# A Soft MoE layer with its logits kept in SBUF, a dispatch softmax by blocks of 512 columns, and combine transposes between output products

## The edit

The logits of all eight token tiles stay in SBUF as `comb`, in natural orientation, and each later becomes its own combine weights and then its own transposes; `combT`, `dwork` and the three-row ring are gone. The dispatch softmax goes by 32 blocks (units) of 512 columns: VectorE subtracts the maximum straight from PSUM into `disp`, and sum and inverse of a unit come one unit later; the multiplication by the inverse is GpSimd's alone. For five of the eight token tiles the combine exponential goes slot by slot on ScalarE, with the negated maximum as bias and the sum from its accumulator; the other three keep a whole-row subtraction, exponential and reduction. Eight slot tiles, not four, are summed early, and for four more all but the last token tile. Combine transposes leave the first stage: those of tiles 0 to 3 stand between the slot tiles 8 to 14 of the second stage, those of 4 to 7 behind the first four output tiles. The output products are one fp32 product per place instead of three of fp32r parts, and nothing is split. Slot statistics go by pairs. The first expert weights have buffers of their own and are loaded from the start.

```diff
-    LR = 3
-    WS = 4
-    DE = 3 * NE // 8
-    EARLY = 4
+    WS = 3
+    NU = LB * TT
+    EB = NE // LB
+    EARLY = 8
+    PAIRS = ST // 2
+    RING = 3
+    SLOTWISE = 5
+    PER_STEP = 4
+    FIRST_SLOTS = 7
...
+        comb = sb("comb", [P, TT, SL])
         phiT = sb("phiT", [P, DH, SL])
+        hT = sb("h3T", [P, DH, B * S])
+        w_more = sb("w_more", [P, WS - 1, SL])
...
+        psL, psT, psE, psC = bank[0:4], bank[4:6], bank[6:8], bank[0:2]
+        psY = bank[2:8] + bank[0:2]
...
+        def turned_at(s):
+            return s // 2 - 4 if s >= 8 and s % 2 == 0 else None
+        def slots_at(s):
+            return 8 if s < 4 else 4
...
+            for k in range(WS - 1):
+                load(k)
...
+            def divide_dispatch(u):
+                t, cols = unit(u)
+                pool.wait_ge(dinv_v, u + 1)
+                part = by_expert(disp[:, t, cols])
+                nc.gpsimd.tensor_tensor(part, part, dinv[:, u % LB, :].unsqueeze(2).broadcast_to([P, EB, NS]),
+                                        ALU.mult).then_inc(dmul_g, 1)
+            def subtract_combine(c):
+                pool.wait_ge(cneg_v, c + 1)
+                row = by_expert(comb[:, c, :])
+                nc.gpsimd.tensor_tensor(row, row, cneg[:, c, :].unsqueeze(1).broadcast_to([P, NE, NS]), ALU.add).then_inc(csub_g, 1)
+            def divide_combine(c, k):
+                pool.wait_ge(cinv_v, c + 1)
+                part = by_expert(comb[:, c, k * 512:(k + 1) * 512])
+                nc.gpsimd.tensor_tensor(part, part, cinv[:, c, :].unsqueeze(1).broadcast_to([P, EB, NS]),
+                                        ALU.mult).then_inc(cmul_g, 1)
...
+            for u in range(NU):
+                divide_dispatch(u)
+                if u in (17, 18, 19, 20, 25, 26, 27, 28):
+                    divide_combine(u // 8 - 2, (u - 1) % 4)
+            for q in range(5):
+                input_scale(q)
+            divide_all(2)
+            subtract_combine(SLOTWISE)
+            subtract_combine(SLOTWISE + 1)
+            divide_all(3)
+            input_scale(5)
+            subtract_combine(SLOTWISE + 2)
+            input_scale(6)
+            input_scale(7)
+            divide_all(4)
+            for c in range(SLOTWISE, TT):
+                divide_all(c)
...
+            def logit(u):
+                t, cols = unit(u)
+                at_least(pe, dsub_v, u - 3)
+                nc.tensor.matmul(psL[u % 4][:], ones[0:96, :], phib[0:96, cols], start=True, stop=False)
+                for c in range(DH):
+                    last = nc.tensor.matmul(psL[u % 4][:], hT[:, c, t * P:(t + 1) * P], phiT[:, c, cols],
+                                            start=False, stop=c == DH - 1)
+                last.then_inc(L_mm, 1)
...
+            def slot_inputs(s, first, end):
+                for t in range(first, end):
+                    pe.wait_ge(dmul_g, LB * t + s // 4 + 1)
+                    last = nc.tensor.matmul(psX(s), disp[:, t, s * P:(s + 1) * P], h_nat[:, t, :],
+                                            start=t == 0 and s % 2 == 0, stop=t == TT - 1, skip_group_check=True)
+                if end == TT:
+                    last.then_inc(xs_mm, 1)
...
+            def transpose_combine(c):
                 for k in range(LB):
+                    pe.wait_ge(cmul_g, LB * c + k + 1)
+                    at_least(pe, cT_a, LB * c + k - 1)
                     for j in range(4):
                         last = nc.tensor.transpose(psC[k % 2][:, j * P:(j + 1) * P],
+                                                   comb[:, c, (4 * k + j) * P:(4 * k + j + 1) * P], ident[:])
                     last.then_inc(cT_mm, 1)
...
+            for u in range(NU):
+                logit(u)
+                if u >= 2 * LB:
+                    for s in range(2 * (u % LB), 2 * (u % LB) + 2):
+                        early_inputs(u // LB - 2, s)
+            for s in range(EARLY):
+                early_inputs(TT - 2, s)
+            for s in range(EARLY, EARLY + 4):
+                pe.wait_ge(dsub_v, NU - LB + 1 + (s - EARLY) // 2)
+                slot_inputs(s, 0, TT - 1)
+            for s in range(EARLY):
+                last = early_inputs(TT - 1, s)
+            last.then_inc(xs_mm, EARLY)
+            for s in range(EARLY, EARLY + 4):
+                slot_inputs(s, TT - 1, TT)
+            pe.wait_ge(dsub_v, NU)
             for s in range(ST):
+                if s == 0:
+                    pe.wait_ge(clip_v, 4)
                 transpose_inputs(s)
+                if EARLY + 4 + s < ST:
+                    slot_inputs(EARLY + 4 + s, 0, TT)
+                c = turned_at(s)
+                if c is not None:
+                    if c == 0:
+                        pe.wait_ge(clip_v, EARLY + 4)
+                    transpose_combine(c)
+                if s == 1:
+                    pe.wait_ge(clip_v, EARLY)
                 if s:
                     experts(s - 1)
             experts(ST - 1)
+            pe.wait_ge(clip_v, ST)
             for t in range(TT):
+                pe.wait_ge(cT_a, LB * (TT if t >= TT - 2 else t + 1))
                 for s in range(ST):
+                    if t == 0:
+                        pe.wait_ge(mixed_v, s + 1)
                     if t == 1 and s == 0:
                         pe.wait_ge(mixed_v, ST)
-                    hi, lo = comb_hi[:, t, s * P:(s + 1) * P], comb_lo[:, s, t * P:(t + 1) * P]
-                    nc.tensor.matmul(psY[t][:, 0:HID], hi, mixed_hi[:, s, :], start=s == 0, stop=False)
-                    nc.tensor.matmul(psY[t][:, 0:HID], hi, mixed_lo[:, s, :], start=False, stop=False)
-                    last = nc.tensor.matmul(psY[t][:, 0:HID], lo, mixed_hi[:, s, :], start=False, stop=s == ST - 1)
+                    last = nc.tensor.matmul(psY[t][:, 0:HID], comb[:, t, s * P:(s + 1) * P], mixed[:, s, :],
+                                            start=s == 0, stop=s == ST - 1)
                 last.then_inc(y_mm, 1)
+                if TT // 2 + t < TT:
+                    transpose_combine(TT // 2 + t)
...
+            def slot_exp(i):
+                c, p = i // NS, i % NS
+                act.wait_ge(cneg_v, c + 1)
+                column = by_slot(comb[:, c, :])[:, p, :]
+                nc.scalar.activation(column, column, ACT.Exp, bias=cneg[:, c, p:p + 1],
+                                     accum_out=csum[:, c, p:p + 1]).then_inc(cslot_a, 1)
+            def combine_exp(c):
+                act.wait_ge(csub_g, c - SLOTWISE + 1)
+                nc.scalar.activation(comb[:, c, :], comb[:, c, :], ACT.Exp).then_inc(cexp_a, 1)
...
             logits_out(0)
+            logits_out(1)
+            slot = 0
+            for v in range(NU + 1):
+                if v:
+                    dispatch_exp(v - 1)
+                if v + 2 < NU:
+                    logits_out(v + 2)
+                if v >= FIRST_SLOTS:
+                    for _ in range(PER_STEP):
+                        slot_exp(slot)
+                        slot += 1
             for s in range(ST):
+                q = s // 2
+                act.wait_ge(snmr_v, q + 1)
                 at_least(act, xT_mm, s - 1)
+                nc.scalar.activation(xh[:, s % 2, :], xc[:, s % (2 * RING), :], ACT.Tanh, bias=snmr[:, q % RING, s % 2:s % 2 + 1],
+                                     scale=srstd[:, q % RING, s % 2:s % 2 + 1]).then_inc(tanh_a, 1)
                 act.wait_ge(xT_mm, s + 1)
                 at_least(act, e_mm, s - 1)
                 nc.scalar.copy(xhT[:, s % 2, :, :].rearrange("p c s -> p (c s)"), psT[s % 2][:, 0:DH * P]).then_inc(xT_a, 1)
+                for _ in range(min(slots_at(s), SLOTWISE * NS - slot)):
+                    slot_exp(slot)
+                    slot += 1
+                if s in (5, 8, 11):
+                    combine_exp(SLOTWISE + s // 3 - 1)
+                c = turned_at(s)
+                if c is not None:
+                    combine_out(c)
+            for c in range(TT // 2, TT):
+                combine_out(c)
...
+            def dispatch_max(u):
+                t, cols = unit(u)
+                dve.wait_ge(L_a, u + 1)
+                at_least(dve, dsub_v, u - LB + 1)
+                nc.vector.reduce_max(dmax[:, u % LB, :], by_expert(comb[:, t, cols]), axis=AX.X).then_inc(dmax_v, 1)
+            def dispatch_subtract(u):
+                t, cols = unit(u)
+                dve.wait_ge(dmax_v, u + 1)
+                nc.vector.tensor_tensor(by_expert(disp[:, t, cols]), by_expert(psL[u % 4][:]),
+                                        dmax[:, u % LB, :].unsqueeze(2).broadcast_to([P, EB, NS]), ALU.subtract).then_inc(dsub_v, 1)
...
+            def combine_max(c):
+                dve.wait_ge(L_a, LB * (c + 1))
+                nc.vector.reduce_max(cneg[:, c, :], by_slot(comb[:, c, :]), axis=AX.X, negate=True).then_inc(cneg_v, 1)
+            def combine_invert(c):
+                if c < SLOTWISE:
```

(138 more changed lines are left out.)

154 lines of the change are left out of this document (29 added, 125 removed).

## What the kernel has to compute

```python
def _L0_ffn_ref(x, phi_w, phi_b, expert_w, expert_b):      # x (4,256,256), phi_w (2048,256), expert_w (64,256,256)
    logits = (jnp.einsum('tzd,ed->tze', x, phi_w) + phi_b).reshape(t, z, n, p)     # n = 64, p = 32
    D = jax.nn.softmax(logits, axis=3)                     # dispatch: over the slots of an expert
    C = jax.nn.softmax(logits, axis=2)                     # combine: over the experts of a slot
    X_tilde = jnp.einsum('tznp,tzd->npd', D, x)
    X_tilde = jnp.clip(X_tilde, -33000.0, 65000.0)
    mu, var = mean and mean square deviation of X_tilde over its last axis
    X_tilde = jnp.tanh((X_tilde - mu) * jax.lax.rsqrt(var + 1e-05))
    Y_tilde = jnp.einsum('npd,ndH->npH', X_tilde, expert_w) + expert_b[:, None, :]
    return jnp.einsum('tznp,npH->tzH', C, Y_tilde)
```

## Where the time went without the edit

| | |
|---|---|
| median of 3 runs | 744.03 us |
| profiled execution, its own time | 744.56 us |
| its span | 742.4 us |
| TensorE (PE) busy | 615.6 us (83%) |
| VectorE (DVE) busy | 473.6 us (64%) |
| ScalarE (ACT) busy | 300.4 us (40%) |
| GpSimd (POOL) busy | 274.0 us (37%) |
| chain that ended last, from 440 us on | issue 13.6%, L1365 13.5%, csum L1483 8.7%, dmax L1492 5.8%, dsum L1503 5.8% |

### Profiler output for the unedited kernel

The page is one execution under the profiler, slowest core; times in us unless marked ns, Lnnn a source line. Parts: engine busy times, 40 slices in busy tenths (PEclk is TensorE's granted clock), DMA queues, the critical chain, the costliest instruction groups (busy, mean ns, idle before and its releaser), DMA issues. The chain is left out here.

```text
span 742.4 us, 10628 instructions
## 1 busy us (share of the span) xinstructions
PE 615.6 (83%) x3820; PEld 485.9 (65%) x3820; DVE 473.6 (64%) x770; ACT 300.4 (40%) x710; POOL 274.0 (37%) x166
## 2 busy tenths in 40 slices
PE   3998999999999899577777777876877458899898
PEld 2586899899899797434555556334444246677798
DVE  4287666766766533624788776599999982765400
ACT  1232454545454561033867733334444433543300
POOL 3035233332323300242755640247777774111000
PEclk9999999999999999878889989978999858999999
DMA  7014122121211000129980000000000524965000
GB/s 233 1 57 142 47 68 79 63 68 73 86 58 58 1 1 1 54 64 212 207 217 1 0 1 1 0 0 1 0 0 1 113 87 143 304 212 164 8 22 29
DMA packets 41561, 53.39 MB, mean 72 GB/s; under 512 B 3632, under 2 KB 37040, under 8 KB 41392
## 3 DMA queue, kind: packets, MB, share of 16 engines
q1 hardware_dynamic: 41520, 52.84, 25.1%
HBM read 48.63 MB, written 4.19 MB: 71 GB/s over the span
## 5 line engine op out<-in xcount | busy, mean ns | idle before, releaser
L187 POOL TENSOR_TENSOR ctx_lo<-ctx_stage,ctx_hi 128x1024 fp32r<-128x1024 f32 x32 | 77.2, 2416 | 159.7 <-DVE ctx_hi L470 159.7
L485 DVE TENSOR_TENSOR pT_lo<-ps,pT_hi 128x512 fp32r<-128x512 f32 x64 | 41.2, 685 | 60.8 <-ACT pT_hi L389 60.7
L284 PE MATMUL ps<-ctx_hi,pT_hi 128*128 128x256 f32 x256 | 75.0, 293 | 2.6 <-DVE pT_lo L485 2.6
L285 PE MATMUL ps<-ctx_lo,pT_hi 128*128 128x256 f32 x256 | 72.4, 283 | 0.0
L286 PE MATMUL ps<-ctx_hi,pT_lo 128*128 128x256 f32 x256 | 72.3, 283 | 0.0
L370 ACT CAST ctxT_hi<-ps 128x512 fp32r<-128x512 f32 x64 | 34.7, 592 | 78.1 <-PE ps L244 78.1
L1328 PE MATMUL pf<-phiT,disp 128*128 128x512 f32 x128 | 63.7, 621 | 0.0
L477 DVE TENSOR_SCALAR_CACHE_REDUCE scores<-ps,qbk 128x512 f32<-128x512 f32 x64 | 47.9, 749 | 19.6 <-PE ps L256 19.1
L1282 POOL TENSOR_TENSOR logits<-logits,cmax 128x2048 f32<-128x2048 f32 x8 | 41.4, 5181 | 45.3 <-DVE dwork L1498 45.3
L389 ACT CAST pT_hi<-ps 128x512 fp32r<-128x512 f32 x64 | 34.4, 591 | 42.5 <-PE ps L269 42.5
L380 ACT ACTIVATE probs<-scores,negmax 128x512 f32<-128x512 f32 x64 | 46.0, 729 | 13.5 <-DVE rowsum L496 13.5
(11 more groups left out here) (189 smaller groups left out, 1598.2 us busy)
## 6 DMA issues: line engine op xcount, KB each, us to landing
ctx_stage<-in_ctx_dram SPq DMA_DIRECT2D x32, 512.0 KB, 3.4
logits<-in_L_ffn_expert_w_dram SPq DMA_DIRECT2D x12, 1024.0 KB, 5.4
dwork<-in_L_ffn_expert_w_dram SPq DMA_DIRECT2D x4, 1024.0 KB, 6.2
qk_parts_dram<-qk_parts SPq DMA_DIRECT2D x8, 384.0 KB, 6.0
q_rows<-qk_parts_dram SPq DMA_DIRECT2D x24, 128.0 KB, 6.2
disp<-qk_parts_dram SPq DMA_DIRECT2D x24, 128.0 KB, 5.4
disp<-in_L_ffn_phi_w_dram SPq DMA_DIRECT2D x1, 2048.0 KB, 9.4
phiT<-in_L_ffn_expert_b_dram SPq DMA_DIRECT2D x4, 512.0 KB, 10.4
```

Source lines behind the costliest of these rows:

```text
L187: nc.gpsimd.tensor_tensor(ctx_lo[:, cols], ctx_in_sb[:, c % SLOTS, :], ctx_hi[:, cols].bitcast(F32), ALU.subtract).then_inc(split_g, 1)
L284: nc.tensor.matmul(pO[q][:, 0:D], pT_hi[:, c % 2, q, cols], hi, start=c == 0 and j == 0, stop=False)
L285: nc.tensor.matmul(pO[q][:, 0:D], pT_hi[:, c % 2, q, cols], lo, start=False, stop=False)
```

## Measured

Faster: a run takes 4.0% less time than it did.

The changed kernel takes 711.84 us (median of 4 runs, 711.54 to 711.99) against 741.68 us of the kernel before on the same chip; the ratio is 0.9596, with a 95% interval of 0.9551 to 0.9641. The forecast was 720 us, with a range of 705 to 736. The profiled execution has a span of 710.2 us against 742.4.

What follows compares the result with a forecast made beforehand. ScalarE was to set the first stage's pace, with VectorE's load there halved. Sum: 744 - 26 (first stage) - 18 (slots and experts) + 20 (output products) = 720 us, range 705 to 736.

Steps and rivals of the forecast that it cites:

- First stage: Softmax stage: six blocks at 2.6 and 26 at 3.4 us, plus 8 and 6: about 118 us, saving 26.
- about half its load: First stage: the change halves VectorE's load, which was 131 of 136 us busy.
- TensorE's 2.85 us a block: First stage: 1.94 us for a block of logits plus 0.91 for two slot products.
- ScalarE's price: First stage: 0.5 us per slot exponential, estimated from longer attention exponentials; 3.3 us a block, so ScalarE sets the pace.
- the block's own terms: First stage, ScalarE: a copy and an exponential, 0.6 us each, and four slot exponentials of 0.5; 3.3 us a block.
- 2.3 us a block for VectorE: First stage: about a quarter of 2.2 + 2.2 + 3.3 us plus a reciprocal, for a block of 512.
- The start with the first six blocks: First stage: 8 us to start and six blocks at 2.6 us.
- What follows the last block: End of the first stage: 6 us to drain.
- Second stage: Slots and experts: about 67 us with waits, ending near 646, where it took 85; saves 18 us.
- 7 us of waits: Second stage: added to ScalarE's slot exponentials (28 us), long ones (6), transposed copies (10), tanh and copies (16); about 67.
- Output products: Last stage: one fp32 product at 0.456 us, 58 us in all against 48, plus 9 for transposes; costs 20 us.
- The strongest way to the other side: First two stages: slot exponentials of 0.85 us plus in-order waits, 4.8 us a block; first saves nothing, time near 757 us.

## Looking back

### Why the prediction was right, and where its steps were wrong

**The main cause.** The kernel went from 741.7 to 711.8 us because the softmax stage of the Soft MoE layer went from 147.0 to 102.0 us. Before, VectorE set it, busy 19.9 of every 20 us in its middle. Now it is TensorE's own stream (102.0 of 102.0 us busy, where it was 102.4 of 147.0), because VectorE's work in it fell from 135.7 to 79.8 us. Two kernels with VectorE's work put back in the new order show this: with 94.1 us of it the stage took 105.6 us, and with 120.0 us it took 125.2. From there to the old 147.0 us are another 22: 15.7 of them are VectorE's further work (the multiplications and slower subtractions above all), 6.1 its idle time. What each other part of the change adds (the order by blocks, the transposes moved out of the stage) was not separated. The lag alone, sum and inverse of a block one block later, is worth 4.8 us of the stage. Work taken off in the old order hardly pays: with seven of eight combine sums, 26 us of VectorE, left out of the kernel before, four executions took 728.6 to 755.7 us, with a median of 741.3 and 8 us gained by the two shortest. In the longest, the one that was traced, two handovers took the time back: the open wait for the exponential and GpSimd's instructions, behind which VectorE's two-input multiplication stood for up to 8.6 us. How often they did so in the other executions was not seen.

**The direction and the total were right**: 720 forecast, 711.8 measured. But the total is right partly by luck, because errors of opposite sign met.

**First stage, wrong by 16 us (118 forecast, 102.0 measured).** That VectorE would fall to about half its load held roughly (135.7 to 79.8 us), and so did TensorE's 2.85 us a block (2.80 in the chain). The step that failed is ScalarE's price: a slot exponential of 64 elements with its accumulator, which gives the sum, was put at 0.5 us, by adding the record of the activation to that of the accumulator read, and ScalarE was to set the pace. These records overlap: eight such pairs passed in 3.10 us, 0.39 us each, though their means add to 0.59. Then the block's own terms, 1.2 + 4 x 0.5 = 3.2 us, went into the sum as 3.4, which is 5 of the 16 us. With 0.39 a block costs ScalarE at most 4 x 0.39 + 0.62 + 0.58 = 2.76 us. In the 23 blocks from 479.3 to 543.8 us VectorE and ScalarE were each busy 60.3 and 60.2 of 64.5 us, 2.6 a block, so the margin is thin, but TensorE sets the pace. The forecast's 2.3 us a block for VectorE had left the slot maxima out.

The two ends of the stage were mis-sized too, against each other. The start with the first six blocks was put at 23.6 us, and the first nine passed in 17.6. What follows the last block was put at 6 us, and TensorE works 19.9 us there on input sums; 12.1 of them are for the four slot tiles of which all but the last token tile is summed early, and no term of the forecast held these.

**Second stage, wrong by 10 us the other way (67 forecast, 77.5 measured).** The forecast added 7 us of waits to ScalarE's work of 60. The work was less, 49.8 us; the step that failed is the waits, which were 28. The weight loads explain little of them (left out, the stage took 75.4 us). Fewer slot exponentials in ScalarE's program go with a shorter stage: with 24 of them gone it took 74.0 us. With all 56 gone, and two of the three long exponentials and most of VectorE's whole-row reductions moved ahead of the stage, it took 65.5 us, and which of these did it is open. Each slot tile passes ScalarE twice, tanh and then the copy of its transpose, and the waits for TensorE between the two (17.5 us in all) are not filled, because the slot exponentials stand behind the copy in program order. The longest of these waits, 5.5 us, comes from VectorE: a slot maximum of 3.65 us stands before the expert outputs that TensorE needs. Both points are read from the trace. Putting copies in the place of two such maxima did not test it, as the copies took 4.1 and 4.4 us beside GpSimd (stage 77.3 us). Nor was it separated what the lower granted clock (0.82 in this stage, 0.75 from 594 us on) adds.

**Output products, right: +20 forecast, +18.7 measured.** One fp32 product takes 6.91/16 = 0.432 us where three of rounded parts took 47.85/128 = 0.374, and the transposes of a tile between products take 2.3 us. The forecast's 0.456 came from groups of eight products that stand in the chain before with 3.65 us; one that stands elsewhere in that chain with 3.46 us would have given 0.433.

**The strongest way to the other side did not happen**: it needed slot exponentials of 0.85 us, and they take 0.39. In-order waiting, its other half, is what the trace of the second stage shows.

### What to carry to other kernels

Before you take work off the busiest engine, ask whether the next thing in its program is ready: look at what would then stand first in its chain, an exponential just issued or another engine's long instruction, and move that too, by smaller blocks and a step of lag. Once another engine sets the pace, as TensorE does here with 2.80 us a block against 2.6 of VectorE and ScalarE, which of those two takes a piece of work no longer matters much. Price small back-to-back instructions by their cadence, the time from one start to the next, and not by the sum of their records. And when you replace work to see what it cost, look in the trace at whether the replacement is cheaper.

### What the runs showed of the hardware

In these traces VectorE's instructions with two SBUF inputs and GpSimd's instructions hold each other up as wholes. A subtraction of 512 columns took 0.63 us, and 4.53 us behind a GpSimd subtraction of 4.50 us; a step on 2 elements, 0.15 us as a rule, took 4.48 us in the second stage of the changed kernel behind such a one:

```profile
604.11 4.54 POOL L1275 TENSOR_TENSOR comb<-comb,cneg 128x2048 f32<-128x2048 f32 x1
604.18 4.48 DVE L1569 SCALAR_TENSOR_TENSOR snmr<-smv,srstd 128x2 f32<-128x2 f32 x1 [0.32 <-POOL srstd L1289]
608.59 0.41 DVE L1575 TENSOR_TENSOR phiT<-pf,phiT 128x256 f32<-128x256 f32 x1
```

With one operand in PSUM the subtraction stayed at 0.63 to 0.71 us beside GpSimd. The Trainium skill, page "SBUF — State Buffer", section "Who interferes with whom", says that a VectorE instruction with two SBUF inputs contends with a GpSimd instruction that reads SBUF, that one with at most one does not, outside the modes that use two ports, and that whoever issues first holds the shared ports for the whole instruction. The subtractions agree with this. The traces show three more things. A copy of 32 columns, with a single SBUF input, took 4.38 us beside a GpSimd subtraction; whether it ran in a two-port mode no trace shows. A waiting instruction may stand behind more than one: a multiplication of 768 columns (0.96 us when undisturbed) started 0.37 us before GpSimd's next instruction and ended only after that and a third one, 8.60 us later, so here it was not the first to issue that went first. And reductions, which have one input, took 3.6 to 3.8 us in the changed kernel with GpSimd at work or not, but in the kernel before with fewer sums a slot maximum took 4.57 us beside GpSimd and 3.55 us while GpSimd was idle. The price in this kernel is another matter: with GpSimd's work in pieces of 512 columns it was nothing (102.0 us for the first stage with either operand), and with four subtractions of whole rows of 2048 columns it was 8.6 us.

ScalarE alternated between exp and tanh from slot tile to slot tile in the second stage with no table load between them; the only one in the trace is at the start of the kernel (1.28 us). The Trainium skill, page "ScalarE: Activation LUTs", section "Table sets: the hidden batching unit", puts both functions into one set, and the trace agrees.
